# A hybrid attention and expert block: constants in packs on two queues, fills on ScalarE, layer norms in halves, and the context added by VectorE

### What is the reference?

```python
x = L0_attn_a_h                                  # (8, 512, 128)
x = x + attn_a(layernorm(x), ...)                # additive attention, with its own layer norm
x = x + ffn(layernorm(x), router_w, w1, w2)      # 8 experts, top 2, sorted into equal chunks
x = x + attn_b(layernorm(x), Wq, Wk, Wv, Wo, bo) # 16 heads of 8, rotary, causal window of 128
x = x + ffn(layernorm(x), router_w, w1, w2)      # the same experts again

def attn_a(h, ...):
    fr = heads(h @ Wr.T)                         # 8 heads of 16
    p = softmax(sl[:, :, :, None] + sr[:, :, None, :])   # the sl term is the same for a whole row
    h_sa = (p @ fr) merged                       # so every token of a sequence gets the same context
    y = h + h_sa @ Wf.T
    return layernorm(y) * ln_gamma + ln_beta

def ffn(x, ...):
    topv, topi = top_k(x @ router_w.T, 2)
    chunks = x[rev].reshape(8, 1024, 128)        # rev: tokens in the order of their expert index
    y = gelu(chunks @ w1) @ w2                   # 128 -> 512 -> 128
    return scatter_add(y * topw)
```

### What does the change do?

The constants are joined on the host into three packs. The first (identity, order mask, head map, attention vector, Wr) and the last half of x go through ScalarE's queue, the first half of x in two parts through SyncE's; the other two packs follow once x is there, and only later work waits for them. Beta is added by GpSimd group by group, after the scores of the additive attention. VectorE adds the context rows out of PSUM to h, where ScalarE had copied them to SBUF and GpSimd had added them. Zero and one fills of `kb`, `vp`, `vd`, `vE` and `qb` (which is `h`) leave GpSimd; ScalarE does a sixteenth of each behind the four Gelus of each turn of the first expert step. The inverse roots of four of the five layer norms are made in two halves of 16 tiles, with other VectorE work issued between their steps.

```diff
+PACKS = {"first": ("ident", "before", "head_of", "attr", "WrT"),
+         "second": ("WfT", "rwT", "gamma", "beta", "bo", "iota", "entry_p", "entry_t", "order"),
+         "third": ("WqT", "WqrT", "WkT", "WkrT", "WvT", "WoT", "causal_t", "cosq", "sinq", "cosk", "sink")}
...
+        X_CUTS = ((0, TILES // 4), (TILES // 4, TILES // 2), (TILES // 2, TILES))
...
         def _(sp):
...
-            for k in C:
-                sp.dma_start(C[k][:], a["c_" + k]).then_inc(const_in, 16)
...
+            for c, (t0, t1) in enumerate(X_CUTS[:2]):
+                sp.dma_start(x[:, t0:t1, :], xt[:, t0:t1, :]).then_inc(x_in[c], 16)
+            sp.wait_ge(x_in[2], 16)
+            for k in ("second", "third"):
+                sp.dma_start(packed[k][:], a["pack_" + k]).then_inc(late_in, 16)
...
         def _(pool):
...
-            pool.memset(kb[:], 0.0).then_inc(fills, 1)
-            pool.memset(vE[:], 1.0).then_inc(fills, 1)
-            pool.memset(vp[:], 0.0).then_inc(fills, 1)
-            pool.memset(vd[:], 0.0).then_inc(fills, 1)
...
-            pool.tensor_tensor(x[:], x[:], beta[:].unsqueeze(1).broadcast_to([P, TILES, D]), ALU.add)\
-                .then_inc(beta_added, 1)
+            pool.wait_ge(late_in, LATE)
+            pool.wait_ge(sr_done, GROUPS + 2)
+            for g in range(GROUPS):
+                x_g = x[:, g * GT:(g + 1) * GT, :]
+                pool.tensor_tensor(x_g, x_g, beta[:].unsqueeze(1).broadcast_to([P, GT, D]), ALU.add).then_inc(beta_added, 1)
...
-            pool.wait_ge(a_act, 6)
-            with pool.Fori(0, GROUPS) as g:
-                hg = h[:, bass.ds(g * GT, GT), :]
-                pool.tensor_tensor(hg, hg, fh[:, tile(g), :].broadcast_to([P, GT, D]), ALU.add).then_inc(y_summed, 1)
-
+            pool.wait_ge(a_dve, 5)
...
-            pool.memset(qb, 1.0).then_inc(fills, 1)
...
         def _(act):
...
+            act.dma_start(packed["first"][:], a["pack_first"]).then_inc(const_in, 16)
+            act.dma_start(x[:, t0:t1, :], a["x"].rearrange("(t p) d -> p t d", p=P)[:, t0:t1, :]).then_inc(x_in[2], 16)
...
+            def fill(G):
+                for buf, value in ((kb, zeros), (vp, zeros), (vd, zeros), (vE, onesf), (h, onesf)):
...
+                    n = v.shape[1] // SGROUPS
+                    ins = act.activation(v[:, bass.ds(G * n, n)], value[:, 0:1].broadcast_to([P, n]), ACT.Copy)
+                ins.then_inc(fills, 1)
...
                 with act.Fori(0, SGROUPS) as G:
                     for c in range(FC):
                         act.wait_ge(h_ready[r], G * FC + (c + 1))
                         act.activation(hid[:, c], bank[1 + c], ACT.Gelu).then_inc(gelu_done[r], 1)
+                    if r == 1:
+                        fill(G)
...
         def _(dve):
...
+            def make_rstd(ln, half, between=lambda k: None):
+                s = slice(half * TILES // 2, (half + 1) * TILES // 2) if half < 2 else slice(0, TILES)
...
+                ch.did(dve.tensor_tensor(h2, even[:, :, 2], odd[:, :, 2], ALU.add))
+                between(0)
+                ch.settle()
...
+                for i in range(3):
+                    ch.did(dve.tensor_tensor(q, r, r, ALU.mult))
+                    between(5 + 3 * i)
                     ch.settle()
...
+                def first_groups(k):
+                    if k % 4 == 0:
+                        body(k // 4, k // 4 % 2)
+
+                make_rstd(ln, 1, first_groups)
...
+            make_rstd(LN_X, 0, second_half)
...
+            def y_sum(g):
+                h_g = h[:, bass.ds(g * GT, GT), :]
+                dve.wait_ge(a_pe, 5 + g // GT)
+                row = bank[g // GT][:, g % GT * D:(g % GT + 1) * D]
+                dve.tensor_tensor(h_g, h_g, row.unsqueeze(1).broadcast_to([P, GT, D]), ALU.add).then_inc(y_summed, 1)
...
+            y_sum(0)
+            for g in range(HALF):
+                y_sum(g + 1)
+                for j in range(GT):
+                    y_stats(g * GT + j)
+            make_rstd(LN_Y, 0, second_y)
+            make_negms(0)
+            y_sum(GROUPS - 1)
+            for t in range(TILES - GT, TILES):
+                y_stats(t)
+            make_rstd(LN_Y, 1)
+            make_negms(1)
+            dve.wait_ge(beta_added, GROUPS)
+            for g in range(GROUPS):
+                add_y(g)
+            make_rstd(LN_1, 0, last_stats)
...
+                    if isinstance(g0, int) and g0 == GROUPS - 1:
+                        make_rstd(LN_3, 0)
                     add_out(g0)
...
         def _(pe):
-            pe.wait_ge(const_in, 16 * NCONST)
-            pe.wait_ge(consts_made, 9)
+            pe.wait_ge(const_in, 16)
+            pe.wait_ge(consts_made, 8)
...
+            pe.wait_ge(late_in, LATE)
             pe.wait_ge(a_dve, 3)
```

More of the change, by code:

```diff
@@ L143, in hybrid_block @@
         bank += [psum(f"bank{k}", 512)[:, :] for k in range(4, 8)]
-        c_shapes = {"ident": P, "before": P, "iota": P, "entry_p": 1, "entry_t": TOPK * TILES, "order": E, "head_of": HA,
-                    "causal_t": P, "cosq": N, "sinq": N, "cosk": N, "sink": N}
-        C = {k: sb("c_" + k, [P, w]) for k, w in c_shapes.items()}
-        causal = sb("causal", [P, P], I32)
[L150 to L155, removed]
+        c_shapes = {"ident": P, "before": P, "head_of": HA, "attr": 1, "WrT": D,
+                    "WfT": D, "rwT": P, "gamma": D, "beta": D, "bo": D, "iota": P, "entry_p": 1, "entry_t": TOPK * TILES,
+                    "order": E,
+                    "WqT": D, "WqrT": D, "WkT": D, "WkrT": D, "WvT": D, "WoT": D, "causal_t": P,
+                    "cosq": N, "sinq": N, "cosk": N, "sink": N}
+        C, packed = {}, {}
+        for name, keys in PACKS.items():
+            packed[name] = sb("pack_" + name, [P, sum(c_shapes[k] for k in keys)])
+            at = 0
+            for k in keys:
+                C[k] = packed[name][:, at:at + c_shapes[k]]
+                at += c_shapes[k]
+        causal = sb("causal", [P, P], I32)
+        W = {k: C[k] for k in ("WrT", "WfT", "WqT", "WqrT", "WkT", "WkrT", "WvT", "WoT")}
+        rwT, attr, gamma, beta, bo = (C[k] for k in ("rwT", "attr", "gamma", "beta", "bo"))
         zeros = sb("zeros", [P, 512])
@@ L405, in _ @@
             xt = a["x"].rearrange("(t p) d -> p t d", p=P)
-            for half in range(2):
-                s = slice(half * TILES // 2, (half + 1) * TILES // 2)
-                sp.dma_start(x[:, s, :], xt[:, s, :]).then_inc(x_in[half], 16)
-            for k in C:
-                sp.dma_start(C[k][:], a["c_" + k]).then_inc(const_in, 16)
[L411 to L417, removed]
+            for c, (t0, t1) in enumerate(X_CUTS[:2]):
[3 more added lines that the diff above has]
+                sp.dma_start(packed[k][:], a["pack_" + k]).then_inc(late_in, 16)
+            sp.dma_start(causal[:], a["c_causal"]).then_inc(late_in, 16)
             def ffn(r):
@@ L695, in _ @@
                            bank[5][:, 0:2 * P].rearrange("p (b c) -> p b c", c=VC)[:, :, 0:HA], ACT.Copy).then_inc(a_act, 1)
[L696 to L707, removed]
+            for half in range(2):
+                act.wait_ge(a_dve, 4 + half)
+                with act.Fori(half * GROUPS // 2, (half + 1) * GROUPS // 2) as g:
+                    for j in range(GT):
+                        t = g * GT + j
+                        ins = act.activation(flat(h[:, tile(t), :]), flat(h[:, tile(t), :]), ACT.Identity,
+                                             bias=negms[:, tile(t)], scale=rstd[:, tile(t)])
+                    ins.then_inc(y_normed, 1)
+            def fill(G):
+                for buf, value in ((kb, zeros), (vp, zeros), (vd, zeros), (vE, onesf), (h, onesf)):
+                    dims = " ".join("abcd"[:len(buf.shape) - 1])
+                    v = buf[:].rearrange(f"p {dims} -> p ({dims})")
+                    if buf is h:
+                        v = v.bitcast(BF16)
+                    n = v.shape[1] // SGROUPS
+                    ins = act.activation(v[:, bass.ds(G * n, n)], value[:, 0:1].broadcast_to([P, n]), ACT.Copy)
+                ins.then_inc(fills, 1)
             def ffn(r):
@@ L738, in _ @@
             ffn(1)
-            act.wait_ge(a_dve, 5)
+            act.wait_ge(a_dve, 6)
             def normalise(g, u):
@@ L819, in hold, with tile_stats, group_stats @@
                 dve.sem_inc(spacer["dve"], 1)
[L821 to L827, removed]
+            newton = new_chain()
+            HALF = GROUPS // 2
+            LN_X, LN_Y, LN_1, LN_2, LN_3 = range(5)
+            def tile_stats(src, t):
+                ins = dve.bn_stats(flat(stat6[:, tile(t), :]), flat(src[:, tile(t), :]))
+                if t % GT == GT - 1:
+                    ins.then_inc(stat_done, 1)
+            def group_stats(g, ready, value):
                 hold(ready, value)
@@ L854, in make_rstd @@
+                between(4)
                 ch.settle()
[L855 to L858, removed]
+                for i in range(3):
```

(49 more changed lines are left out.)

123 lines of the change are left out of this document (68 added, 55 removed).

### What does the profiler show before the change?

One profiled execution on the slowest core, in us unless ns is written; L12 is line 12 of the kernel. 1 busy time (PEld: TensorE's weight loads), 2 busy tenths in 40 slices (PEclk: granted clock), 3 DMA queues, 4 the chain that ended last, 5 costly groups with the idle time before them and its releaser, 6 DMA issues.

```text
span 905.0 us, 18856 instructions
## 1 busy us (share of the span) xinstructions
PE 633.9 (70%) x5346; PEld 449.9 (50%) x5346; DVE 481.4 (53%) x1355; ACT 447.7 (49%) x1067; POOL 553.4 (61%) x547
## 2 busy tenths in 40 slices
PE   0850346887876901975999999999766578887750
PEld 0330333565644700543777777777554356655540
DVE  5536874111111137897999999999667111111106
ACT  0513322433333233667999999989443143334314
POOL 7056202677777644687877887778400577777744
PEclk9975575999999955996999999999885699999985
DMA  6000120122232250254333232221020122222216
GB/s 188 0 1 0 42 97 15 44 76 73 76 97 77 67 221 1 71 177 138 100 96 87 84 85 80 84 81 39 1 93 0 36 71 75 75 72 75 76 54 256
DMA packets 51969, 69.67 MB, mean 77 GB/s; under 512 B 8929, under 2 KB 38625, under 8 KB 51169
## 3 DMA queue, kind: packets, MB, share of 16 engines
q1 hardware_dynamic: 43744, 52.50, 18.3%
q0 software_dynamic: 8192, 16.79, 6.1%
HBM read 48.28 MB, written 20.97 MB: 77 GB/s over the span
## 4 chain that ended last, share of the span: by engine, by line
POOL 31%; PE 23%; issue 20%; DVE 9%; DMA 8%; SPq 3%; ACT 2%; POOLq 1%; DVEq 1%; ACTq 0%
POOL sb_results L649 14%; PE bank L1308 8%; POOL sb_results L570 7%; POOL y_dram L576 6%; DMA sb_results<-xn_dram,sb_tcol 5%; PE bank L1278 3%; PE ps_s L1300 2%; PE ps_s L1191 2%; PE ps_s L1287 1%; DMA qk_dram<-sb_results 1%; DMA sb_results<-y_dram 1%; DVE sb_results L1053 1%; PE ps_s L1255 1%; POOL sb_vp L637 1%; DVE sb_x L1079 1%
## 5 line engine op out<-in xcount | busy, mean ns | idle before, releaser
L570 POOL DMA_INDIRECT sb_results<-xn_dram,sb_tcol x128 | 122.7, 958 | 149.6 <-DVE sb_ecol L1032 111.8
L649 POOL TENSOR_TENSOR sb_results<-sb_results,sb_c_causal_t 128x512 f32<-128x512 f32 x128 | 163.6, 1279 | 40.9 <-ACT sb_results L795 39.2
L576 POOL DMA_INDIRECT y_dram<-sb_results,sb_ecol x128 | 125.2, 978 | 58.9 <-issue 37.1
L726 ACT ACTIVATE sb_results<-ps_s 128x512 f32<-128x512 f32 x96 | 57.3, 597 | 208.0 <-PE ps_s L1300 208.0
L801 ACT ACTIVATE sb_results<-ps_s,sb_nm 128x128 f32<-128x128 f32 x512 | 147.6, 386 | 13.2 <-DVE sb_nm L1128 10.8
L1308 PE MATMUL bank<-sb_w2b,sb_results 128*128 128x128 f32 x1024 | 131.3, 291 | 0.0
L1308 PEld LDWEIGHTS bank<-sb_w2b,sb_results 128*128 128x128 f32 x1024 | 129.0, 208 | 1.4 <-issue 1.0
L1048 DVE COPY sb_xs<-ps_s 128x512 f32<-128x512 f32 x32 | 22.1, 692 | 168.5 <-PE ps_s L1287 168.5
L1124 DVE COPY_PREDICATED ps_s<-sb_causal,ps_s 128x256 f32<-128x256 int32 x256 | 97.0, 424 | 11.3 <-PE ps_s L1350 10.3
L1128 DVE TENSOR_REDUCE sb_nm<-ps_s 128x2 f32<-128x256 f32 x256 | 96.0, 417 | 0.0
L1300 PE MATMUL ps_s<-sb_xs,sb_w1b 128*128 128x512 f32 x192 | 92.2, 618 | 1.6 <-DVE sb_xs L1048 1.6
(11 more groups left out here) (164 smaller groups left out, 1066.4 us busy)
## 6 DMA issues: line engine op xcount, KB each, us to landing
sb_h<-qk_dram SPq DMA_DIRECT2D x32, 288.0 KB
sb_kb<-qk_dram SPq DMA_DIRECT2D x288, 32.0 KB
sb_results<-y_dram SPq DMA_DIRECT2D x6, 1024.0 KB, 9.5
qk_dram<-sb_results SPq DMA_DIRECT2D x8, 768.0 KB, 5.4
xn_dram<-sb_h SPq DMA_DIRECT2D x16, 256.0 KB, 2.0
sb_w1b<-in_w SPq DMA_DIRECT2D x16, 256.0 KB, 2.8
sb_w2b<-in_w SPq DMA_DIRECT2D x16, 256.0 KB, 3.3
sb_results<-xn_dram,sb_tcol POOLq DMA_INDIRECT x128, 2.5
```

Source lines behind the costliest of these rows:

```text
L570: pool.indirect_dma_start(xg[:, k, j, :], None, xn_dram[n], bass.IndirectOffsetOnAxis(ap=tcol[:, k, j:j + 1], axis=0))\
L576: pool.indirect_dma_start(y_dram[n], bass.IndirectOffsetOnAxis(ap=ecol[:, k, j:j + 1], axis=0), ys[:, k, j, :], None).then_inc(y_out[r][k] ...
L649: pool.tensor_tensor(pTc[:, s % LANES].rearrange("p (k q) -> p k q", q=P), pT[:, s % LANES].rearrange("p (k q) -> p k q", q=P), C["causal_ ...
```

### What were the times without the change?

| | |
|---|---|
| time, median of 3 runs | 906.44 us (903.45 to 907.54) |
| profiled execution | 906.87 us, span 905.0 us |
| busy: PE, VectorE, ScalarE, GpSimd | 70%, 53%, 49%, 61% of the span |
| chain that ended last, by engine | GpSimd 31%, PE 23%, issue 20%, VectorE 9%, DMA 8% |
| one `bn_stats` of a tile in a run of them | about 0.21 us (4 in 0.86 us) |
| chain of a layer norm over 32 tiles, undisturbed | 78.17 to 81.76 us: 3.6 us |
| VectorE, 128x512 float32, one operand in PSUM (L900, L1103) | 0.69 us |
| ScalarE, 128x512 bfloat16 from SBUF (L721) | 0.72 us |
| ScalarE, table load before the Gelu (L726), 16 in the first expert step | 1.28 us each |
| PE, second multiplication of one turn (L1308) | 3.59 us |

### What was expected?

No engine bounds the whole kernel; where the change acts, a serial chain of load, layer-norm steps and matrix engine does. Gains of 6.7 + 3.0 + 3.3 + 2.7 = 15.7 us take 906.4 to 890.7; predicted 891 us, between 885 and 899.

### Did it help?

Change in run time: -1.4%.

The kernel after the change takes 892.98 us (median of 4 runs, 892.09 to 894.42) beside 906.62 us before (4 runs, 903.45 to 907.54). These two medians differ by 13.6 us; the ratio, 0.9857 with a 95% interval of 0.983 to 0.9885, makes it 13.0 us of 906.62, between 10.4 and 15.4. The profiled execution took 892.09 us, the fastest of the four, with a span of 890.3 us, where that of before had 905.0. The forecast was 891 us.

A forecast was written before the change was run, and what follows sets the result against it.

The forecast's parts named there:

- The start: Up to the first use of a constant: VectorE gets there at about 16.3 instead of 23.02 us, 6.7 us gained.
- The fills off GpSimd gain nothing: it waited there anyway.: Zero and one fills leaving GpSimd: claimed to gain nothing, as GpSimd waited there anyway.
- The fills on ScalarE: Fills behind the Gelus: about 2.6 us a turn, fitting into the Gelus' wait of 6.5 us a turn.
- The way in which the kernel was to become slower: Fills and 1.28 us table load outlast PE's gap; 16 turns lose 2 us each, about 923 us; slower: chance 0.06.
- Beta in pieces: Softmax weights' multiplication beside GpSimd's beta addition: about 1.3 us instead of 4.31 with 1.1 us pieces, 3.0 us gained.
- The second norm: Context sum to first router: ScalarE's normalisation about 4 us earlier, of all this 3.3 us kept at the router.
- The last norm: Between projection's end and first transposition, 6.6 us: half the chain runs ahead, 2.7 us gained, less some delay.
- some delay: At the last norm: an unsized delay of the first groups, to be taken off the 2.7 us gain.
- the other three terms: Gains forecast behind the start: shift of beta 3.0, second norm 3.3, last norm 2.7 us.

### Why was the prediction nearly right in its number and wrong in one of its steps?

The main cause of the 13.0 us is the start: 8.95 of the 14.7 us by which the profiled executions differ (905.0 and 890.3) are gained before the reduction over the additive scores, which comes at 41.02 us instead of 49.97. Two waits stood there one behind the other, and the change removed both. Before, VectorE's small steps of the first norm were held from 13.75 to 16.57 us, until GpSimd's start-up fills (zeros and ones into four large buffers) ended at 16.53; and the first cast of a constant then waited until 23.02 us for the last of 26 transfers. With the packs alone, on the kernel before, the kernel took 903.38 us, the reduction came 3.8 us earlier, and a `tensor_scalar` still ended with the fills at 16.43. With everything of the change but the fills, which stayed on GpSimd, the reduction came at 46.91, 5.9 us later than with the whole change, and the kernel took 898.69 us, 5.7 longer than the 892.98 of the change. The packs are worth 3.8 us alone; moving the fills is worth 5.9 us once the constants are early and the first norm's chain and x are in halves. (The two give 9.7 us rather than 8.95 because with the fills in place the rest of the change had the reduction 0.8 us later than the packs alone, 46.91 against 46.15.) The 5.9 us are not the fills' alone. With the packs alone the whole chain took 6.15 us where an undisturbed one takes 3.6, so the hold cost about 2.5 us there, an estimate. Of the 5.1 us between that kernel's reduction (46.15) and that of the whole change (41.02), the other 2.6 would be the gain of the halves, which gained nothing while the fills held VectorE.

- **The start: right place, undersized, and for a wrong reason in part.** Predicted: x, 16 `bn_stats` and a half chain then limit, and VectorE comes to the cast of the order mask at 16.3 instead of 23.02 us, 6.7 gained. It came there at 14.05. x had landed by 9.70 us, and from there the half chain mixed with the other `bn_stats` took 4.3 us (9.71 to 14.05), where 5.5 us from about 10.7 us were forecast.
- **The step that failed: "The fills off GpSimd gain nothing: it waited there anyway."** It is true that GpSimd had nothing else to do, and beside the point: it held VectorE. With the fills on GpSimd, a `tensor_scalar` of 128 by 16 elements started at 10.09 and took 6.33 us, up to 16.42, and the fills ended at 16.39; without them it takes 0.16 us. The forecast of the start silently assumed an undisturbed chain, which is true only because the fills left. So the 6.7 us had the benefit of the moved fills in them, while the forecast gave them to the packs and the half chain. Before, the same hold (2.8 us) cost nothing, as the wait for the constants behind it was longer; that is why the wait for the constants alone looked like the cost.
- **The fills on ScalarE: they fit, as forecast.** Predicted: about 2.6 us a turn of the first expert step, which fit into the wait for PE; at the rate that the forecast names, 0.72 us for 512 elements, its 1,577 elements make only 2.2. Measured: 2.27 us a turn (0.73 + 0.24 + 0.24 + 0.44 + 0.62), ScalarE's idle time ahead of those Gelus down from 102.9 us, with the fills on GpSimd, to 76.5, and the step at 162.75 us with fills on ScalarE and 162.60 without. The way in which the kernel was to become slower, fills that outlast PE's gap, did not happen.
- **Beta in pieces: right in mechanism and size.** Predicted: the 4.31 us multiplication waits for GpSimd's 8.80 us addition, 3.0 us to gain. The stretch from the reduction to the head sums of the context gained 2.66 us. With beta in one piece again and all else as after, the multiplication took 7.49 us and those head sums came 6.8 us later; with the pieces as the only change to the kernel before it took 0.48, and that kernel ran in 903.71 us beside 907.25.
- **The second norm: 3.3 us predicted, 2.57 measured, from the head sums to the ranking of the first router.** ScalarE's normalisation did come early, at 64.19 instead of 82.28 us, of which 11.6 us had been gained ahead of it: 6.5 us. Most of that is given back. GpSimd's gamma waits for the second half of VectorE's chain; letting it start at once changed nothing (892.53 us), since gamma then holds the chain, which takes 7.65 us instead of 3.47. And the half chain put between the first groups of the router slows them: the groups take 18.85 us, and 16.6 with the chain whole (before: 17.22). And some 1.2 of the 2.57 us come with beta's pieces and not from this norm: the sixteen multiplications of the context took 2.02 us at a granted clock of 1.00 after, 3.21 at 0.61 before, and 2.05 at 1.00 in the kernel before with the pieces as its only change.
- **The last norm: 2.7 us predicted, 1.97 measured, and 1.2 in other runs.** The first normalisation of the second router comes 2.11 us after the attention's last addition instead of 5.42, 3.3 us gained; 1.3 of it is lost again in the groups, which the forecast had called "some delay" and put at less. Three other profiled kernels with the same code there lost 2.1 (their groups took 18.56 to 18.57 us, those of the change 17.84, those of before 16.50), so part of the 1.97 is the luck of one execution.

The errors offset each other: the start brought 2.25 us more than predicted, the other three terms together 1.8 less (7.2 instead of 9.0). That the sum came out as 16.15 us in the four stretches against 15.7 is partly luck. The halves of the two router norms, by themselves, show no gain in the time: with both chains whole the kernel took 893.7 us beside 892.98 (ratios to before of 0.9845 and 0.9857), as they gain 1.2 to 1.9 us at the second router and lose 1.5 at the first.

What stays open: packs and moved fills with the first chain whole were not run, and so the split of the 5.1 us is an estimate. The fills moved alone, with the constants as before, were not run either; that they would have gained nothing by themselves is read from the 3.71 us in which VectorE, done with the norm, still waited for a constant. And the attention stretch from the third norm's chain to the last addition takes 302.2 to 302.5 us in the five profiled kernels that have the change's attention code, and 301.2 to 302.0 in the three that have that of before. Nothing in these runs says why, and the difference is no larger than the scatter of the medians.

### What carries over to other kernels?

When a chain waits twice, the longer wait hides the other, and removing one gains only the difference: look for what the chain would meet next, as here the fills (5.9 us, with the halves that they had kept from counting) behind the constants (3.8 us). An engine that has nothing to do is not free to use if its instructions hold another engine: long fills belong on an engine that waits and holds nobody, and a long GpSimd instruction beside a critical VectorE step is cut into pieces, so that the step waits for one piece only. A chain of small dependent steps is worth splitting where the engine would idle ahead of it, as ahead of the second router's first normalisation (5.42 to 2.11 us); where its steps land between work that PE is waiting for, it costs as much as it saves.

### What did the runs show of the hardware?

A VectorE instruction can be held until the GpSimd instruction that is running ends, and the profile counts the hold as busy time: 6.33 us for 128 by 16 elements, 7.49 for 64 by 512. What is held depends on both. Under GpSimd's fills, 16 `bn_stats` took 3.19 us and a `TENSOR_TENSOR` 0.19 us, undisturbed, while the `TENSOR_SCALAR` was held; under GpSimd's two-operand multiplications (1.27 us) VectorE's `TENSOR_TENSOR` (1.23) and `SCALAR_TENSOR_TENSOR` (1.13) were held as well. Two instructions issued behind the held `TENSOR_SCALAR`, a `SCALAR_TENSOR_TENSOR` (6.26 us) and a `bn_stats` (6.12), ended with it; whether they were held themselves or stood behind it, the trace does not tell. The Trainium skill, page "SBUF — State Buffer", section "SBUF: two separate sides", describes the SBUF ports that GpSimd and VectorE share as an exclusive lock for a whole instruction, with VectorE instructions of two SBUF inputs concerned only against a GpSimd instruction that reads SBUF; the traces agree, with 0.19 us under the fills and 1.23 us under the multiplications.

Between the fills VectorE did not get in: its `TENSOR_SCALAR` was issued under the fill that ended at 10.60 us and got through only after three more, at 16.42. Between the pieces of beta it did: the multiplication took 1.16 us after the change and 0.48 with the pieces as the only change to the kernel before, and ended 0.3 us behind the piece under which it had started, as it ended 0.3 us behind the whole addition before (56.00 and 55.71). It does not take a gap between them: the records show none in either case, as each fill and each piece starts 0.03 to 0.05 us before the one ahead of it ends. Why the fills let nothing in, no run here shows.

The hold seems to work the other way too: the piece behind the multiplication took 1.44 and 1.49 us in these two kernels, the others about 1.26. A piece is also longer than an eighth of the one instruction of 8.80 us, which would be 1.10, and so eight of them take 10.01 us.
